# Maxima of the first attention pass from the keys in place, in pairs of units

### Which function is being tuned?

```python
x = _layernorm(x + self_attention(x, w_qkv, w_o))               # 4 x 256 tokens, 512 wide
# cross attention, for each of the 4 batches:
hidden = concatenate([ctx, x], axis=1)                          # 1601 + 256 rows
q = (x @ Wq.T).reshape(b, 256, 16, 96)
k = (hidden @ Wk.T).reshape(b, 1857, 4, 96)
v = (hidden @ Wv.T).reshape(b, 1857, 4, 96)
scores = einsum('bkgqd,bksd->bkgqs', q, k) / sqrt(96)
out = einsum('bkgqs,bksd->bkgqd', softmax(scores), v)           # softmax over the 1857 keys
x = _layernorm(x + out @ Wo.T)
x = _layernorm(x + feed_forward_with_adapters(x))
```

### What was edited?

The first pass's units no longer read copies of keys and queries with 96 rows together. They read the key and query arrays in place, as the later passes do: for each side one matmul of 64 rows on KX and one on KD, accumulated. The copies, their buffers and their semaphores go; the copies into KE stay, now issued once per block. A block's first unit waits for the split of its keys. The units are placed in pairs between the projections, at eight places in a batch instead of thirteen.

```diff
@@ -869,9 +869,8 @@
 def projection_steps(ahead):
 
     last = len(CHUNKS) - 1
-    behind = {("k", 2, 2): [0], ("v", 2, 4): [1], ("v", 2, 5): [2], ("k", 3, 0): [3],
-              ("k", 4, 2): [4], ("v", 4, 8): [5], ("v", 4, 9): [6], ("k", 5, 0): [7],
-              ("k", 6, 1): [8], ("v", 5, 10): [9, 10], ("v", 5, 11): [11, 12], ("v", 6, 14): [13, 14], ("v", 6, 12): [15]}
+    behind = {("k", 2, 1): [0, 1], ("v", 2, 5): [2, 3], ("k", 4, 1): [4, 5], ("v", 4, 9): [6, 7],
+              ("k", 6, 1): [8, 9], ("v", 5, 10): [10, 11], ("v", 5, 11): [12, 13], ("v", 6, 14): [14, 15]}
     s = []
     for k, x in enumerate(projections()):
         s += [("proj", k)]
@@ -984,10 +983,6 @@
         def over(address, name, shape, dt=F32):
             return nc.alloc_sbuf_tensor_at(name, shape, dt, offset=address)
 
-
-        k_first = over(pf_mem, "b_k_first", [HD2, 2, S2], F32R)
-        q_first = over(-(-(pf_mem + 4 * 2 * S2) // 64) * 64, "b_q_first", [HD2, 2, BANK], F32R)
-        assert pf_mem + 4 * 2 * (S2 + BANK) + 64 <= pr_mem + 4 * 8 * BANK
 
         v_head, k_pair = 4 * 2 * NT2 * (HD2 + 1), 4 * 4 * S2
         wo_mem = (kx_mem + k_pair - 4 * 2 * FT * D) // 64 * 64
@@ -1026,7 +1021,6 @@
         h_hi, h_lo = sem("b_h_hi", NCH), sem("b_h_lo", NCH * C)
         q_in, q_hi, q_lo = sem("b_q_in", 16 * 6 * PASSES), sem("b_q_hi", 2 * PASSES), sem("b_q_lo", 2 * PASSES)
         full, kv_hi, kv_lo = sem("b_full", NP), sem("b_kv_hi", NP), sem("b_kv_lo", NP)
-        first_q_in, first_k_in = sem("b_first_q_in", 64), [sem(f"b_first_k_in{i}", 64) for i in range(len(BLOCKS))]
         ends_in = [sem(f"b_ends_in{i}", 32 * (len(BLOCKS), 1)[i]) for i in range(KV2 // 2)]
         m_full, mx_made = sem("b_m_full", UNITS2 * PASSES), sem("b_mx_made", UNITS2 * PASSES, 1)
         neg_made, row_full, row_made = sem("b_neg_made", PASSES), sem("b_row_full", PASSES), sem("b_row_made", 2 * PASSES)
@@ -1156,26 +1150,10 @@
                                       (qraw[again, 1, :], src[SIDE:HD2])):
                         sp.dma_start(dst.rearrange("d (h t) -> d h t", h=2), rows).then_inc(q_in.sem, 16)
 
-            def first_queries(b):
-
-                if b:
-                    sp.wait_ge(pv_part.sem, pv_part.at(b, parts_until(0)))
-                sp.wait_ge(q_hi.sem, q_hi.at(b, 2))
-                for s in range(2):
-                    for dst, src in ((q_first[0:SIDE, s, :], q[side(s), 0, QH, :]),
-                                     (q_first[SIDE:HD2, s, :], q[rest(s)[0], 0, QD, :])):
-                        sp.dma_start(f(dst), f(src)).then_inc(first_q_in.sem, 16)
-
-            def first_keys(b, block, tile):
+            def first_ends(b, block):
 
                 c0, n = BLOCKS[block]
                 for s in range(2):
-                    if tile == 0:
-                        dst, src = k_first[0:SIDE, s, c0:c0 + n], kx[side(s), 0, KX, c0:c0 + n]
-                    else:
-                        dst, src = k_first[SIDE:HD2, s, c0:c0 + n], kx[rest(s)[0], 0, KD, c0:c0 + n]
-                    sp.dma_start(f(dst), f(src)).then_inc(first_k_in[block].sem, 16)
-                for s in range(2 if tile else 0):
                     sp.dma_start(f(kx[rest(s)[0], 0, KE, c0:c0 + n]), f(kx[rest(s)[0], 0, KD, c0:c0 + n])).then_inc(ends_in[0].sem, 16)
 
             def load_attended(b):
@@ -1211,12 +1189,10 @@
                         sp.dma_start(bias_s[:], bias.to_broadcast([P, D])).then_inc(bias_in, 16)
                 elif kind == "proj":
                     what, j, i = proj[arg[0]]
-                    if (what, j, i) == ("k", 1, 0):
-                        first_queries(b)
-                    if what == "k" and i != 1 and (j % 2 or j == NCH - 1):
+                    if what == "k" and i == KTILES - 1 and (j % 2 or j == NCH - 1):
                         sp.wait_ge(kv_hi.sem, kv_hi.at(b, arg[0] + 1))
-                        first_keys(b, j // 2, i)
-                        if (j, i) == (NCH - 1, KTILES - 1):
+                        first_ends(b, j // 2)
+                        if j == NCH - 1:
                             for s in range(2):
                                 sp.dma_start(f(kx[rest(s)[0], 1, KE, :]), f(kx[rest(s)[0], 1, KD, :])).then_inc(ends_in[1].sem, 16)
                 elif kind == "scores" and arg[0] == 0 and b == END:
@@ -1294,23 +1270,16 @@
                 if p == 0 and i == 0:
                     pe.wait_ge(kv_lo.sem, kv_lo.at(b, 4))
                 pe.wait_ge(mx_made.sem, mx_made.at(b, UNITS2 * p + i - 1))
-                if p == 0:
-
-                    if i == 0:
-                        pe.wait_ge(first_q_in.sem, first_q_in.at(b, 64))
-                    if t == 0:
-                        pe.wait_ge(first_k_in[block].sem, first_k_in[block].at(b, 64))
+                pair = p // 2
+                if i == 0:
+                    pe.wait_ge(q_hi.sem, q_hi.at(b, 2 * (p + 1)))
+                if p == 0 and t == 0:
+                    last = max(k for k, x in enumerate(proj) if x[0] == "k" and x[2] != 1 and CHUNKS[x[1]][0] < c0 + n)
+                    pe.wait_ge(kv_lo.sem, kv_lo.at(b, last + 1))
+                for kc, qc in ((KX, QH), (KD, QD)):
                     for s in range(2):
-                        mm = pe.matmul(out[:, s * BANK:s * BANK + n], q_first[:, s, at], k_first[:, s, c0:c0 + n],
-                                       start=True, stop=True)
-                else:
-                    pair = p // 2
-                    if i == 0:
-                        pe.wait_ge(q_hi.sem, q_hi.at(b, 2 * (p + 1)))
-                    for kc, qc in ((KX, QH), (KD, QD)):
-                        for s in range(2):
-                            mm = pe.matmul(out[:, s * BANK:s * BANK + n], q[side(s), p % 2, qc, at],
-                                           kx[side(s), pair, kc, c0:c0 + n], start=kc == KX, stop=kc == KD)
+                        mm = pe.matmul(out[:, s * BANK:s * BANK + n], q[side(s), p % 2, qc, at],
+                                       kx[side(s), pair, kc, c0:c0 + n], start=kc == KX, stop=kc == KD)
                 mm.then_inc(m_full.sem, 1)
 
             def shift_row(p, b):
```

### What did one profiled run look like?

One profiled execution on the slowest core, in us unless ns is written; L12 is line 12 of the kernel. 1 busy time (PEld: TensorE's weight loads), 2 busy tenths in 40 slices (PEclk: granted clock), 3 DMA queues, 4 the chain that ended last, 5 costly groups with the idle time before them and its releaser, 6 DMA issues.

```text
span 1844.1 us, 33981 instructions
## 1 busy us (share of the span) xinstructions
PE 1796.8 (97%) x12264; PEld 1521.2 (82%) x12264; DVE 1252.0 (68%) x2241; ACT 1145.8 (62%) x1984; POOL 731.9 (40%) x760
## 2 busy tenths in 40 slices
PE   6999999999999999999999999999999999999998
PEld 5888888888888788888878898879778888887776
DVE  5766666666666831578875688856888656888555
ACT  6666657667566642457785377774577853778621
POOL 5766758677685541302222112204022221115531
PEclk9999999999999999999999999999999999999999
DMA  5111102111120235510102401104111024200220
GB/s 178 30 30 30 46 11 57 28 28 28 28 57 12 80 143 201 126 30 26 33 12 62 107 3 35 29 18 127 30 28 33 14 67 136 100 16 10 89 94 29
DMA packets 69842, 103.36 MB, mean 56 GB/s; under 512 B 10324, under 2 KB 48596, under 8 KB 68952
## 3 DMA queue, kind: packets, MB, share of 16 engines
q1 hardware_dynamic: 69720, 101.69, 18.4%
HBM read 69.58 MB, written 20.99 MB: 49 GB/s over the span
## 4 chain that ended last, share of the span: by engine, by line
PE 54%; DVE 3%; DMA 1%; ACT 1%; issue 1%; SPq 0%; POOL 0%; POOLq 0%; DVEq 0%
PE b_o_ps L1369 18%; PE b_s L1345 15%; PE b_m L1312 4%; PE b_s L1285 3%; PE b_s L1281 3%; PE b_m L1392 3%; PE b_o_ps L1285 3%; PE b_o_ps L1281 2%; DMA a_hid<-x_t 1%; DVE b_mx L1586 1%; PE b_m L1304 1%; PE b_o_ps L1416 1%; PE b_m L1285 0%; DVE b_kx L1572 0%; ACT b_pf L1492 0%
## 5 line engine op out<-in xcount | busy, mean ns | idle before, releaser
L1369 PE MATMUL b_o_ps<-b_pr,b_v 64*97 64x512 f32 x2880 | 408.5, 392 | 0.9
L1123 DVE TENSOR_TENSOR b_pr<-b_pf,b_pr 128x1024 fp32r<-128x1024 f32 (+1 forms) x240 | 315.1, 1313 | 101.2 <-ACT b_pr L1117 100.7
L1345 PE MATMUL b_s<-b_q,b_kx 64*128 64x512 f32 (+2 forms) x2400 | 329.6, 396 | 3.5 <-ACT b_pf L1492 3.3
L1492 ACT ACTIVATE b_pf<-b_s 128x1024 f32<-128x1024 f32 (+1 forms) x240 | 246.1, 1025 | 127.5 <-PE b_s L1345 122.3
L1369 PEld LDWEIGHTS b_o_ps<-b_pr,b_v 64*97 64x97 f32 x2880 | 264.5, 159 | 62.6 <-PE b_o_ps L1369 6.5
L1586 DVE TENSOR_REDUCE b_mx<-b_m 128x2 f32<-128x1024 f32 (+1 forms) x256 | 281.3, 1116 | 38.5 <-PE b_m L1312 35.8
L1345 PEld LDWEIGHTS b_s<-b_q,b_kx 64*128 64x128 f32 (+2 forms) x2400 | 236.4, 181 | 59.3 <-ACT b_pf L1492 25.3
L453 PE MATMUL a_ring<-a_xt,w_a 128*128 128x512 f32 x1128 | 276.4, 396 | 0.0
L1117 ACT ACTIVATE b_pr<-b_pf 128x1024 fp32r<-128x1024 f32 (+1 forms) x240 | 254.4, 1060 | 22.6 <-PE b_o_ps L1369 16.6
L453 PEld LDWEIGHTS a_ring<-a_xt,w_a 128*128 128x128 f32 x1128 | 207.0, 189 | 40.6
L509 PE MATMUL a_ring<-a_wo,a_y 128*128 128x512 f32 x768 | 191.1, 397 | 1.3 <-DVE a_y L732 1.3
(11 more groups left out here) (158 smaller groups left out, 2939.6 us busy)
## 6 DMA issues: line engine op xcount, KB each, us to landing
hraw<-in_ctx_t SPq DMA_DIRECT2D x92, 128.0 KB, 2.3
raw_a<-in_w_qkv SPq DMA_DIRECT2D x30, 384.0 KB, 3.2
raw_a<-in_w_o SPq DMA_DIRECT2D x32, 256.0 KB, 2.9
queries<-a_q SPq DMA_DIRECT2D x24, 256.0 KB, 2.0
attended<-b_y SPq DMA_DIRECT2D x32, 192.0 KB, 2.1
y_first<-attended SPq DMA_DIRECT2D x4, 1536.0 KB, 6.9
x_t<-a_xt SPq DMA_DIRECT2D x2, 2048.0 KB, 7.7
b_qraw<-queries SPq DMA_DIRECT2D x32, 128.0 KB, 2.8
```

The costliest lines, as they stand in the source:

```text
L1123: e.tensor_tensor(pr[0:rows, k % LAG, LO, at], pf[0:rows, k % 2, at], f(pr[0:rows, k % LAG, HI, at]), ALU.subtract).then_inc(done.sem, 1)
L1345: mm = pe.matmul(ps_s[0:rows, s * BANK:(s + 1) * BANK], kx[at, p // 2, kc, t0:t0 + rows], q[at, p % 2, qc, :], start=i == 0, stop=i == len ...
L1369: mm = pe.matmul(sum_of(s), v[side(r), slot(2 * (p // 2) + s), a, t, :], pr[side(r), k % LAG, m, s * BANK:(s + 1) * BANK], start=t == 0 an ...
L1492: act.activation(pf[0:rows, k % 2, :], ps_s[0:rows, :], ACT.Exp, scale=SCALE_B).then_inc(exp_done.sem, 1)
```

### What were the times without the change?

| what | value |
|---|---|
| median of three runs | 1843.51 us |
| the profiled execution | 1845.92 us, span 1844.1 us |
| TensorE (PE) | 1796.8 us busy, 97% of the span |
| VectorE (DVE) | 1252.0 us, 68% |
| ScalarE (ACT) | 1145.8 us, 62% |
| GpSimd (POOL) | 731.9 us, 40% |
| granted TensorE clock | 0.997 of full speed |
| first-pass matmuls of the units (L1304) | 128 |
| later-pass matmuls of the units (L1312) | 768 |
| reduction of a unit on VectorE (L1586) | 256 times, 1116 ns on average |

### What happened to the run time?

The edit hardly moved the run time (+0.29%).

The changed kernel takes 1850.31 us (median of six runs, 1845.7 to 1851.13) against 1843.59 us in the runs beside it. The ratio of the runs is 1.0029, with a 95% interval from 1.0018 to 1.0039. It makes 5.3 us of 1843.6, where the two medians lie 6.7 us apart; the change costs about 5 us.

What follows compares the result with a forecast made beforehand. The prediction took TensorE, 97% busy, to bound the kernel where the change acts. It summed 1843.5 + 12.8 (depth) + 4 (pairing) - 4.3 (waits) - 4 (load) to about 1852 us, range 1843 to 1860.

Steps and rivals of the forecast that it cites:

- the streaming is equal: First-pass unit: two matmuls of 96 rows and the replacing four of 64 rows in pairs both take 0.47 us.
- the round trip costs 0.4 us: Between 128-row projections and 64-row units: about 0.2 us for each change of depth, 0.4 us there and back.
- 0.4 us for each of 32 trips: Cross attention's projections: eight pairs of units in each of four batches make 32 round trips, adding 12.8 us.
- the pairing as a cost of 4 us: Second unit of a pair waits for one more maximum: about 1 us per batch, 4 us in all.
- 4.3 us of waits removed: TensorE's path in the first pass: 2.8 us of waits for maxima and 1.5 us for copied keys go.
- the load: Last chunk's loads: a later TensorE waits less for them, giving back 4 us in the sum.
- free beside TensorE: Copies of the first pass: they run beside TensorE, so only the 1.5 us wait for copied keys was counted.

### Why the direction was right and the size a little high

**The main cause: changes of the matmuls' depth.** The projections use matmuls 128 rows deep, the first pass's units now 64 rows, at eight places in each of four batches. With the units made 128 rows deep, all else as in the change, the kernel took 1842.04 us instead of 1850.31, and a projection stage 71.62 us instead of 74.05. That is 2.43 us for eight round trips (from 128 rows to 64 and back), 0.30 us net for each, 9.7 us in four batches. With the same 64-row matmuls at thirteen places instead of eight it took 1855.77 us and 1.48 us more in a stage, again 0.30 us net for each additional round trip. The number of matmuls is not the cause: the thirteen places have the same matmuls as the eight, and a lone unit of four took 0.2 us more than its streaming, as a pair of eight did. Units of 96 rows cost nothing of the kind: with the pairs alone put into the kernel before, a pair took 0.93 us and the projection behind it 2.10. Whether it is the 64 rows as such, or that two matmuls use the two halves of the rows at once, no run separates.

The ledger of a projection stage, each step a kernel that was run:

| kernel | stage, us | step |
|---|---|---|
| before: copies, 96 rows, 13 places | 72.97 | |
| the same in pairs, 8 places | 72.62 | pairing -0.35 |
| in place, 128 rows, in pairs | 71.62 | no copies -1.00 |
| after: in place, 64 rows, in pairs | 74.05 | depth +2.43 |

That the step of 1.00 us is the copies and not the change from 96 to 128 rows is seen in its place: 0.96 us of it lie in the one key projection that waits for the last chunk's rows (4.59 against 3.63 us).

The sum is +1.08 us in a batch, 4.3 us in four if the first batch is like the others; the ratio of the runs, 1.0029, makes 5.3 us of 1843.6. The remaining 1 us is not assigned. In the prediction's terms the runs make +9.7 for the depth, -1.4 for the pairing and -4.0 for the copies, where it had +12.8, +4, and -4.3 and -4 for waits and load. So the time came out near the forecast for the right main cause, and also because the pairing was taken 5.4 us too dear and the gain from waits and load 4.3 us too large, which largely cancel. That part is luck.

**Right: the streaming is equal and the round trip costs 0.4 us.** The prediction read 0.2 us each way where the trace went between 64-row attention matmuls and 128-row projections (its rows of 1.36 and 1.17 us name seven and ten matmuls of the chain; the timeline has ten in both groups). In the changed kernel a pair takes 1.12 us where 128-row units take 0.92, and the projection behind it 2.29 where it takes 2.09. The Trainium skill, page "TensorEngine Tiling (Array Packing)", section "Key Properties", states that a change of the tiling mode, not of the tile alone, drains TensorE. The trace agrees in that weights hardly load ahead across the change: the pair's begin to load 0.07 us ahead of the end of the last matmul, with 128-row units 0.28 us ahead.

**Too high: 0.4 us for each of 32 trips, 12.8 us, all on the path.** The net was 9.7 us. A TensorE that comes later waits less: without changes of depth it waited 1.1 us for the maxima in a batch's stage, with them 0.7. In the second batch the first four pairs cost 1.58 us, what the fifth cost was taken back at the wait for the maxima, and the last three cost 0.89.

**Wrong: the pairing as a cost of 4 us.** The prediction added about 1 us in each batch for the second unit of a pair, which waits for one more maximum. The wait came: with the pairs alone put into the kernel before, it was 1.1 us instead of 0.7. But that kernel took 1845.0 us, a ratio of 1.0008 with an interval that holds 1 (0.9997 to 1.0019), and its stage was 0.35 us shorter: the key projection that waits for the last chunk's rows became 0.56 us shorter (5.15 to 4.59), the rest 0.2 us longer. The step that failed counted one wait and left out that another stood near it on the same path.

**Wrong in its parts: 4.3 us of waits removed.** Of these the 2.8 us for the maxima stayed (0.7 us in each batch, before and after); only the 1.5 us for the copied keys, in the first batch, went.

**Right in its direction, mostly on another ground: the load.** The prediction said that a little is given back because a later TensorE waits less for the last chunk's rows, and the sum took 4 us for it without working it out. The traces show 5.1 us of such waits before and none after, and in the batches 1 to 3 the projection that waits became 1.6 us shorter in each (5.15 to 3.56). With the copies put back into the changed kernel 1.2 us of waits came back, so a later TensorE alone does not end them. Taking the copies away is worth 1.00 us in a batch when TensorE is not held up (72.62 to 71.62) and 0.57 us when it is (with the copies put back, 74.62 against 74.05); the 0.4 us between them is the part that the prediction's ground explains. So the copies were not free beside TensorE, as the prediction put it: the last chunk's rows land later with them. In the second batch the kernel before issued two copies of 128 KB right behind the four loads of 256 KB, and the last load landed 5.99 us after its issue; without the copies the longest of the four took 4.1 us:

```profile
1029.96 0.04 issue
1030.01 5.99 DMA a_hid<-x_t
```

### What carries over to other kernels?

Count how often TensorE changes between matmuls of 128 and of 64 rows, not only the columns that it streams. Here a round trip cost 0.40 us at the place and 0.30 us net, and 96 rows beside 128 cost nothing that could be seen (a pair 0.93 us against 0.92). A copy that keeps the depth uniform can be worth more than it costs, here 2.43 us against 1.00 in a batch, and where 64 rows are wanted they should come in few long groups. Where several waits stand near one another on a path, the price of one is not its length: a delay ahead of a load's arrival is in part free, as far as the load's own issue does not wait for the delayed engine. Here 1.5 us of delay were worth 0.4.

### What did the runs show that was not expected?

The part of the program ahead of the change moves almost as much as the change does. In the first two profiles TensorE waits 4.3 us about 30 us into the run, in code that the change leaves alone, and behind that wait the granted clock falls to 0.50, the lower of its two levels (1.2 GHz), for some microseconds; in the kernel after it was 0.60 from 41 to 44 us, after 3 us in which TensorE worked for 0.75 us, where the kernel before had 1.00. In the profile of the kernel before, the first projection of the cross attention began at 725.51 us, in the one after at 727.44, and in those of the four experiments between 728.3 and 729.65. So the 1.9 us between the spans of the first two profiles arose before the changed code. Behind that point the pair shows no difference, because what the batches 1 to 3 lost (3.2 us) is as much as the kernel before lost in its batch 0 (77.44 us against 74.17).

The mean granted clock helps to compare like with like. Among the runs at 0.995, eight of the kernel before had spans of 1842.6 to 1844.6 us and three of the changed one 1848.3 to 1849.3; at 0.998, four were between 1838.1 and 1841.4 and a fifth at 1844.1, against one at 1843.9. Against runs of the same clock the change costs 5 to 6 us, in line with the ratio.
